# A transformer layer on eight cores: 28 of 32 normalised tiles transposed by DMA instead of by TensorE

## The chip, the cores and the metric

One Trainium2 chip, eight cores. Each core computes one of eight batch elements by itself, with no traffic between cores. The metric is the device time of one execution in microseconds, that of the slowest core; lower is better.

## What is computed

For one core x is 2048 x 1024 in float32. The reference, cut to what matters:

```
h = layernorm(x)
Q, K, V = h @ Wq + bq, h @ Wk + bk, h @ Wv + bv      # 16 heads of 64
S = Q K^T / 8 + mask        # mask: -inf above the diagonal, else -0.25 * log(distance)
x = x + (softmax(S) V) @ Wo + bo
h = layernorm(x)
x = x + h @ Wf + bias       # Wf (1024 x 1024) is built from four small tensors
```

## The kernel before

The rows of x are 16 tiles of 128; four tiles are a chunk of 512 query rows, so there are four chunks. A tile is normalised by VectorE (`norm_apply`, line 710) into one of two places of `xnrot`, in bfloat16 with the rows on the partitions. The projections need it with the features on the partitions. For that TensorE transposes the tile in eight 128x128 passes (line 1044) into one of two PSUM banks (`gp`), and VectorE (line 736) or ScalarE (line 968) reads the bank into `xnT`, which holds one chunk (four places). K and Q groups (line 1057) read all four places, V groups (line 1067) one of them. After the attention the output projection's groups `O` (line 1093) are added to the residual rows (line 773), the sum is normalised again, tiles 16 to 31, transposed in the same way into one of two places of `xn2T`, and read by the feed-forward groups `F` (line 1103), whose result with the bias goes out (line 782).

All eight-pass groups, `T`, `K`, `Q`, `V`, `O` and `F`, share the two banks in turn: a group waits until the group two before it has been read. They fill the gaps of the attention: a step computes the scores of one block of 128 keys for two heads (lines 1118, 1120), ScalarE takes the exponential (line 996), VectorE multiplies by the decay (line 857), TensorE multiplies by V and sums the denominators (lines 1142, 1148). There are 320 steps, more of them in later chunks; six P tiles lie between ScalarE and TensorE.

The order is made before the run: `attention_fill` lists the groups with the step by which each is due, `make_fill` spreads them over the steps, `make_orders` simulates the engines with assumed durations (for example 4.0 us for a store, 5.0 for an x load) and fixes the order in which TensorE, VectorE and ScalarE go through their work. In the list a feed-forward pair follows the output projection of the next tile (lag of one tile):

```
labels = oproj(0)
for i in range(1, 12):
    labels += oproj(i) + ([("T", NT)] if i == 1 else []) + ffn(i - 1) + [("T", NT + i)]
```

What is left when the attention ends is written out by hand (`tail`). SP issues the loads of x, of the residual rows and the stores, in program order. GpSimd issues the weights and adds the two biases by accumulating DMAs (`plus_bo`, line 665, and `plus_bf`, line 671).

Of the kernel before, what the change touches and what calls it, by code (L numbers as in the profile page):

```python
# [22 lines left out]
PR = 6  # L23

# [19 lines left out]

PASSES = {"T": FT, "K": FT, "Q": FT, "V": FT, "N": 4, "B": 1, "O": FT, "F": FT}
# [30 lines left out]
def either(lab):  # L76

    return lab[0] in ("K", "Q") and lab[1] < 3 or lab[0] == "T" and lab[1] < 12


def attention_fill():
# [3 lines left out]
    def due(labels, c, start):  # L85

        for lab in labels:
            lag = {"K": -4, "Q": -4, "N": -2, "B": -1, "T": 0}
            out.append((lab, start + (lab[1] // 2 if lab[0] == "V" else lag[lab[0]])))
# [24 lines left out]
def make_fill():  # L114
# [45 lines left out]
    def choose(j):  # L160

        for x in queue:
            if x[0] not in "NB" and ready(x, j):
                return x
            if x[0] == "Q" and queue[queue.index(x) + 1][0] == "T":
                return None
        return None

    for j in range(n):
# [18 lines left out]
        for x in [x for x in queue if x[0] in "NB" and ready(x, j)][:1 - beside if lab else None]:  # L188
# [27 lines left out]
def make_orders(plan):  # L216
# [15 lines left out]

    for s in plan:
# [4 lines left out]
    for k in pe:  # L238
# [8 lines left out]
        else:  # L247
            _, lab, k0, k1 = k
            what, n = lab[0], lab[1]
            of = {"T": [("A", n)], "K": [("E", ("T", 4 * n + j)) for j in range(4)], "V": [("E", ("T", n))],  # L250
                  "Q": [("E", ("T", 4 * n + 3))], "N": [("SQ", n, 2 * lab[-1]), ("SQ", n, 2 * lab[-1] + 1)],
                  "B": [("BM",) + lab[1:]], "O": [("Z", n // 4 * PAIRS + PAIRS - 1)], "F": [("E", ("T", NT + n)), n == 0 and ("WR", 7)]}[what]
# [4 lines left out]
            if k1 == PASSES[what]:  # L257
                task("end", ("D", lab), 0.0, k)
                more = []
                if what == "T" and n >= NT + 2:  # L260
                    more = [("D", ("F", n - NT - 2, 1))]
                elif what == "Q" and n:
# [24 lines left out]
    for n in range(2 * NT):  # L287
# [4 lines left out]
        task("dve", ("A", n), 0.75, ("R", n), n and ("A", n - 1), n >= 2 and ("D", ("T", n - 2)))  # L292
# [142 lines left out]
def build_program():  # L435
    nc = bass.Bass("TRN2", target_bir_lowering=False, dynamic_dma_scratch_size=8192)
# [15 lines left out]
    with ExitStack() as TOP:  # L452
# [13 lines left out]
        s_bv = [sem("bv_in_a"), sem("bv_in_b")]  # L466
        s_out = [sem("out_slot0"), sem("out_slot1")]
# [32 lines left out]
        xnT, at_xnT = place("xnT", FT * 512, BF16)  # L500
# [32 lines left out]
        xn2T, _ = place("xn2T", 2 * FT * 128, BF16, at=at_xnT + 4096)  # L533
# [7 lines left out]
        xn2Tv = xn2T[:, :].rearrange("p (s a n) -> p s a n", s=2, a=FT)  # L541
# [46 lines left out]
        def _(s):  # L588
            def load_x(n):
                dst, got, _ = x_tile(n)  # L590
                s.dma_start(out=dst, in_=dx[n * 128:(n + 1) * 128, :]).then_inc(got, 16)
# [7 lines left out]
            for n in range(7, NT):  # L599

                s.wait_ge(s_xn, n - 2)
                load_x(n)
            for i in range(NT + 4):
                if i < NT:
                    if i < 3:

                        s.wait_ge(s_xn, NT - 2 + i)
                    elif i == 3:

                        s.wait_ge(s_grp, GROUP_AT[("Q", NCH - 1, PAIRS - 1)] + 1)  # L610
                    else:
                        s.wait_ge(*evicted(("O", i - 4, 1)))
                    s.dma_start(out=res_tile(i), in_=dx[i * 128:(i + 1) * 128, :]).then_inc(s_res[i % 4], 16)
                if i >= 4:
                    t = i - 4
                    for ch in range(2):
                        s.wait_ge(*evicted(("F", t, ch)))
                        o = (t % 2) * 1024 + ch * 512
                        s.dma_start(out=dout[t * 128:(t + 1) * 128, ch * 512:(ch + 1) * 512],
                                    in_=outb[:, o:o + 512]).then_inc(s_out[t % 2], 16)  # L620
# [5 lines left out]
        def _(g):  # L626
# [7 lines left out]
            def load_x(n):  # L634
                dst, got, _ = x_tile(n)
                g.dma_start(out=dst, in_=dx[n * 128:(n + 1) * 128, :]).then_inc(got, 16)
# [46 lines left out]
        def _(v):  # L683
# [20 lines left out]
            def norm_apply(n):  # L704
# [19 lines left out]
            def evict(lab):  # L724
# [3 lines left out]
                if what == "T":  # L728
                    n = lab[1]
                    if n < NT:  # L730
                        dst = xnTv[:, :, (n % 4) * 128:(n % 4 + 1) * 128]
                    else:
                        if n >= NT + 2:
                            v.wait_ge(s_grp, GROUP_AT[("F", n - NT - 2, 1)] + 1)
                        dst = xn2Tv[:, n % 2]
                    v.tensor_copy(dst, ps[:, :].bitcast(BF16).rearrange("p (a n) -> p a n", a=FT)
# [492 lines left out]
```

## Time and profile before

| | us |
|---|---|
| device time, median of 3 runs | 562.12 (561.31 to 563.0) |
| profiled execution, span of the slowest core (7) | 559.8 |
| spans of the eight cores in it | 555.4 to 559.8 |
| TensorE busy in that span | 517.1 (92%) |
| VectorE busy | 461.3 (82%) |
| ScalarE busy | 381.9 (68%) |

The profile gives spans, from a core's first to its last instruction; the profiled execution's whole time is not among its figures, so its span stands for it, 2.3 us below the median of the runs. All rows are those of core 7. TensorE's durations are modelled and overlap in a run of matmuls, so sums of them count more than the time that passes.

### The profile page before, as it was taken

The page shows a single profiled execution, that of the slowest core. Times are in us where ns is not written, and L with a number is a line of the kernel's source. Part 1 is how long each engine was busy: PE and PEld are TensorE (multiplying, and loading weights), DVE is VectorE, ACT ScalarE, POOL GpSimd, SP SyncE. Part 2 cuts the span into 40 slices and gives each one's busy share as a digit, 9 for nine tenths or more (in the row PEclk, how much of TensorE's full clock was granted, in tenths as well). Part 3 has the DMA queues.
Part 4 walks back from the last instruction along what each step waited for, and adds up shares of the span by engine and source line. Part 5 has one row for each costly group of instructions (what it writes and reads, how often), then busy time and mean ns, then how long its engine had stood idle before and what let it go on. Part 6 is the DMA issues. An engine that isn't in the chain of part 4 may idle for free.

```text
span 559.8 us, 16753 instructions; the slowest of 8 cores (555.4 to 559.8 us)
## 1 busy us (share of the span) xinstructions
PE 517.1 (92%) x6096; PEld 241.2 (43%) x6096; DVE 461.3 (82%) x830; ACT 381.9 (68%) x526; POOL 38.3 (7%) x51
## 2 busy tenths in 40 slices
PE   1798989899999999989999999999999999999986
PEld 1334444344443444444444444444545444444442
DVE  5645999999999999887777887887888888888683
ACT  3425776778888879866767777777778777786010
POOL 7000000000000000000000020201101011111110
PEclk9999999999999999989999999999999999999999
DMA  8999231000120000010000089756566666457574
GB/s 200 187 170 253 78 114 39 3 2 2 40 78 2 8 34 1 2 47 33 1 3 2 1 121 185 150 137 148 135 152 152 152 151 141 97 130 171 146 153 150
DMA packets 16479, 52.77 MB, mean 94 GB/s; under 512 B 2000, under 2 KB 2000, under 8 KB 15632
## 3 DMA queue, kind: packets, MB, share of 16 engines
q0 software_dynamic: 7328, 28.05, 27.5%
q1 hardware_dynamic: 9072, 23.65, 12.7%
q8 instruction: 52, 0.85, 0.7%
q14 instruction: 27, 0.22, 0.1%
HBM read 51.69 MB, written 8.39 MB: 107 GB/s over the span
## 4 chain that ended last, share of the span: by engine, by line
PE 69%; DVE 9%; ACT 8%; issue 7%; DMA 5%; DVEq 0%; ACTq 0%; POOLq 0%
PE gp L1057 18%; PE stP L1118 11%; PE pv L1142 10%; PE gp L1093 8%; PE gp L1067 8%; PE gp L1103 8%; ACT PT L996 5%; PE pr L1148 4%; DMA Wo<-wo 3%; PE gp L1044 2%; DMA x<-bfn 1%; DVE stat L700 1%; DVE x L773 1%; DVE V L748 1%; DVE attnT L874 1%
## 5 line engine op out<-in xcount | busy, mean ns | idle before, releaser
L996 ACT ACTIVATE PT<-stP,negc 128x1024 bf16<-128x1024 f32 (+1 forms) x320 | 301.4, 983 | 81.8 <-PE stP L1120 80.1
L857 DVE TENSOR_TENSOR PT<-PT,decay 128x1024 bf16<-128x1024 bf16 (+1 forms) x320 | 190.7, 603 | 35.0 <-ACT PT L996 33.2
L1142 PE MATMUL pv<-PT,V 128*32 128x256 bf16 (+3 forms) x2560 | 101.4, 258 | 1.5 <-DVE PT L857 0.5
L1118 PE MATMUL stP<-QT,KT 64*128 64x512 bf16 (+1 forms) x320 | 94.5, 350 | 5.2 <-ACT PT L996 5.0
L1120 PE MATMUL stP<-QT,KT 64*128 64x512 bf16 (+1 forms) x320 | 95.1, 352 | 0.0
L1148 PE MATMUL pr<-PT,ones 128*32 128x256 bf16 (+3 forms) x1280 | 81.2, 257 | 0.7 <-issue 0.7
L1067 PE MATMUL gp<-Wv,xnT 128*128 128x512 bf16 x256 | 67.3, 385 | 8.6 <-DVE V L748 5.0
L1142 PEld LDWEIGHTS pv<-PT,V 128*32 128x32 bf16 x2560 | 56.7, 96 | 38.2 <-issue 35.9
L1057 PE MATMUL gp<-xnT,Wk 128*128 128x512 bf16 x256 | 66.7, 389 | 2.5 <-ACT xnT L968 2.0
L1057 PE MATMUL gp<-xnT,Wq 128*128 128x512 bf16 x256 | 65.0, 380 | 1.0 <-DVE KT L755 0.9
L1093 PE MATMUL gp<-Wo,attnT 128*128 128x512 bf16 x256 | 63.3, 380 | 2.4 <-DVE x L773 1.7
L1103 PE MATMUL gp<-Wf,xn2T 128*128 128x512 bf16 x256 | 63.6, 380 | 2.0 <-DVE outb L782 1.2
L1118 PEld LDWEIGHTS stP<-QT,KT 64*128 64x128 bf16 x320 | 22.6, 93 | 70.4 <-issue 67.3
L874 DVE TENSOR_TENSOR attnT<-pv,recip 64x512 bf16<-64x512 f32 x64 | 44.0, 687 | 4.8 <-ACT recip L1006 3.9
L1067 PEld LDWEIGHTS gp<-Wv,xnT 128*128 128x128 bf16 x256 | 21.6, 99 | 38.5 <-issue 20.7
L1103 PEld LDWEIGHTS gp<-Wf,xn2T 128*128 128x128 bf16 x256 | 22.8, 97 | 34.0 <-issue 11.4
L1057 PEld LDWEIGHTS gp<-xnT,Wq 128*128 128x128 bf16 x256 | 23.1, 98 | 32.3 <-issue 8.7
L1057 PEld LDWEIGHTS gp<-xnT,Wk 128*128 128x128 bf16 x256 | 22.6, 99 | 33.2 <-issue 12.6
L1093 PEld LDWEIGHTS gp<-Wo,attnT 128*128 128x128 bf16 x256 | 22.0, 97 | 34.4 <-issue 13.8
L1044 PE MATMUL gp<-ident_s,xnrot 128*128 128x128 bf16 x256 | 23.3, 233 | 14.3 <-DVE xnrot L710 13.7
L1148 PEld LDWEIGHTS pr<-PT,ones 128*32 128x32 bf16 x1280 | 34.6, 97 | 1.3 <-issue 0.8
L782 DVE TENSOR_TENSOR outb<-gp,x 128x512 f32<-128x512 f32 x32 | 22.1, 690 | 9.9 <-PE gp L1103 9.3
(71 smaller groups left out, 432.1 us busy)
## 6 DMA issues: line engine op xcount, KB each, us to landing
xrot<-x SPq DMA_DIRECT2D x21, 512.0 KB, 4.5
x<-bfn POOLq DMA_DIRECT2D x16, 512.0 KB, 6.4
out<-outb SPq DMA_DIRECT2D x32, 256.0 KB, 3.3
xrot<-bo POOLq DMA_DIRECT2D x12, 512.0 KB, 5.8
xfirst<-x SPq DMA_DIRECT2D x4, 512.0 KB, 6.2
Wk<-wk POOLq DMA_DIRECT2D x2, 1024.0 KB, 21.3
Wq<-wq POOLq DMA_DIRECT2D x2, 1024.0 KB, 27.0
Wv<-wv POOLq DMA_DIRECT2D x2, 1024.0 KB, 32.6
```

The costliest lines, as they stand in the source:

```text
L857: v.tensor_mul(pt, pt, decay[:, off + no:off + 512].unsqueeze(1).to_broadcast([128, 2, 512 - no])).then_inc(s_pm, 1)
L874: ins = v.tensor_mul(out, pv[x:x + 64, :].rearrange("p (d m q) -> p d m q", d=2, q=64), recip[x:x + 64, :].rearrange("p (m q) -> p m q", q ...
L996: a.activation(p_tile(g, no), st_tile(g, no), AF.Exp, bias=negc[:, c * 8 + p % 2 * 4 + p // 2:][:, 0:1]).then_inc(s_exp, 1)
L1044: ins = t.transpose(ps[:, :].bitcast(BF16)[:, k * 128:(k + 1) * 128], xnrot[:, o + k * 128:o + (k + 1) * 128], ident[:, 0:128])
L1057: ins = t.matmul(ps[:, :], W[:, o:o + 128], xnTv[:, k, :], start=(k == 0), stop=(k == FT - 1))
L1067: ins = t.matmul(ps[:, :], xnTv[:, k, j * 128:(j + 1) * 128], Wv[:, half * 4096 + k * 512:half * 4096 + (k + 1) * 512], start=(k == 0), st ...
L1093: ins = t.matmul(ps[:, :], attnT[:, o + k * 512:o + k * 512 + 128], Wo[:, k * D + ch * 512:k * D + (ch + 1) * 512], start=(k == 0), stop=( ...
L1103: ins = t.matmul(ps[:, :], xn2Tv[:, i % 2, k], Wf[:, k * D + ch * 512:k * D + (ch + 1) * 512], start=(k == 0), stop=(k == FT - 1))
L1118: t.matmul(stP[g % 2][:, no:512], KT[0:64, ks:ks + 128], QT[0:64, qs + no:qs + 512], start=True, stop=True, tile_position=(0, 0))
L1120: t.matmul(stP[g % 2][:, 512 + no:1024], KT[64:128, ks:ks + 128], QT[64:128, qs + no:qs + 512], start=True, stop=True, tile_position=(64, ...
L1142: t.matmul(pv[x:x + 32, half * 256 + no // 2:(half + 1) * 256], V[:, vo + h * 64 + half * 32:vo + h * 64 + half * 32 + 32], p_part(g, h, a ...
L1148: ins = t.matmul(pr[x:x + 32, no // 2:256], ones32[:, :], p_part(g, h, a, no), start=first, stop=last, tile_position=(0, x), skip_group_ch ...
```

## The change

Tiles 0 to 3 are transposed as before. From the fifth tile on (`BY_PE = 4`) SP issues a DMA transpose from `xnrot` into `xnT`, which is now a ring of six places (`XS`), used by the second normalisation as well; `xn2T` goes. A chunk uses places 0 to 3 or 2 to 5 in turn, and in odd chunks the tiles are normalised in the order 2, 3, 0, 1, as `place_of` says, so that two tiles of the next chunk can land while the present one is still read. In even chunks the last V groups come in that order too. The transpose waits for the last reader of its place (`readers`). The feed-forward pair of a tile follows two output projections later instead of one. Per-partition space for the descriptors of GpSimd's DMAs goes from 8192 to 4096 bytes.

```diff
+BY_PE = 4
+XS = 6
+def place_of(n):
+    c, j = divmod(n, 4)
+    return 4 * c + (j + 2 * (c % 2)) % 4
+def slot_of(tile):
+    return tile % 4 + 2 * (tile // 4 % 2)
+def slot2_of(i):
+    return i % XS
+def readers(n):
+    if n < NT:
+        tile = place_of(n)
+        c = tile // 4 - 1
+        before = [4 * c + j for j in range(4) if slot_of(4 * c + j) == slot_of(tile)]
+        if not before:
+            c -= 1
+            before = [4 * c + j for j in range(4) if slot_of(4 * c + j) == slot_of(tile)] if c >= 0 else []
+    else:
+        i = n - NT
+        if i >= XS:
+            return [("F", i - XS, 1)]
+        c = NCH - 1 if slot2_of(i) >= 2 else NCH - 2
+        before = [4 * c + j for j in range(4) if slot_of(4 * c + j) == slot2_of(i)]
+    return [("V", t, h) for t in before for h in range(2)] + ([("K", c, PAIRS - 1), ("Q", c, PAIRS - 1)] if before else [])
...
-        out += [("V", t + j, 1)] + ([("T", t + 4 + j)] if c + 1 < NCH else [])
+        out += [("V", t + (j if c % 2 else (j + 2) % 4), 1)]
...
-    labels = oproj(0)
-    for i in range(1, 12):
-        labels += oproj(i) + ([("T", NT)] if i == 1 else []) + ffn(i - 1) + [("T", NT + i)]
+    labels = oproj(0) + oproj(1)
+    for i in range(2, 12):
+        labels += oproj(i) + ffn(i - 2)
...
-    stretch(fill=whole([("F", 11, 0)]), av=prev)
-    tail = ffn(11)[1:] + oproj(12) + oproj(13) + [("O", 14, 0), ("T", NT + 12), ("O", 14, 1), ("O", 15, 0),
-            ("T", NT + 13), ("O", 15, 1)] + ffn(12) + [("T", NT + 14)] + ffn(13) + [("T", NT + 15)] + ffn(14) + ffn(15)
+    stretch(fill=whole([("F", 10, 0)]), av=prev)
+    tail = (ffn(10)[1:] + ffn(11) + oproj(12) + oproj(13) + oproj(14) + ffn(12) + oproj(15) + ffn(13) + ffn(14)
+            + ffn(15))
...
-        task("dve", ("A", n), 0.75, ("R", n), n and ("A", n - 1), n >= 2 and ("D", ("T", n - 2)))
+        task("dve", ("A", n), 0.75, ("R", n), n and ("A", n - 1),
+             n >= 2 and (("D", ("T", n - 2)) if n - 2 < BY_PE else ("dma", "t", n - 2)))
+        if n >= BY_PE:
+            task("dma", ("dma", "t", n), 3.5, ("A", n), n > BY_PE and ("dma", "t", n - 1), *[("D", lab) for lab in readers(n)])
...
-    nc = bass.Bass("TRN2", target_bir_lowering=False, dynamic_dma_scratch_size=8192)
+    nc = bass.Bass("TRN2", target_bir_lowering=False, dynamic_dma_scratch_size=4096)
...
+            def turn(n):
+                if readers(n):
+                    s.wait_ge(s_grp, max(GROUP_AT[lab] for lab in readers(n)) + 1)
+                s.wait_ge(s_xn, n + 1)
+                s.dma_start_transpose(out=xnT_tile(n), in_=xnrot[:, (n % 2) * 1024:(n % 2 + 1) * 1024]
+                                      ).then_inc(s_tr[n % 2], 16)
...
+            for n in range(BY_PE, NT):
+                if n + 3 < NT:
+                    s.wait_ge(s_xn, n + 1)
+                    load_x(n + 3)
+                turn(n)
...
+            for i in range(4):
+                load_res(i)
+            for i in range(NT):
+                if i + 4 < NT:
+                    load_res(i + 4)
+                turn(NT + i)
+                if 2 <= i < NT - 1:
+                    store(i - 2)
+            for t in range(NT - 3, NT):
+                store(t)
...
-                if n >= 2:
+                if 2 <= n < BY_PE + 2:
                     v.wait_ge(s_grp, GROUP_AT[("T", n - 2)] + 1)
+                elif n >= 2:
+                    v.wait_ge(*turned(n - 2))
...
-                        t.wait_ge(*evicted(("T", 4 * c + 3)))
+                        if c == 0:
+                            t.wait_ge(*evicted(("T", 3)))
+                        else:
+                            t.wait_ge(*turned(4 * c + 2))
+                            t.wait_ge(*turned(4 * c + 3))
...
-                        t.wait_ge(*evicted(("T", NT + i)))
+                        t.wait_ge(*turned(NT + i))
```

## Rows read from the trace of the kernel before

**Rows 1.** The view of the cores: span and mean granted clock.

```profile
core 7: 559.8 us, clock 0.996
```

**Rows 2.** The page's busy times and shares of the span.

```profile
PE 517.1 (92%) x6096; PEld 241.2 (43%) x6096; DVE 461.3 (82%) x830; ACT 381.9 (68%) x526; POOL 38.3 (7%) x51
```

**Rows 3.** The page's chain that ended last, by engine.

```profile
PE 69%; DVE 9%; ACT 8%; issue 7%; DMA 5%; DVEq 0%; ACTq 0%; POOLq 0%
```

**Rows 4.** Stretches: length, PE, PEld, DVE, ACT, POOL busy, PEclk, DMA share, GB/s.

```profile
82.00:140.00 58.00, 55.33 (x628) 24.59 (x626) 56.12 (x109) 43.57 (x73) 0.00 (x0) 1.00 0.05 15
...
339.00:522.00 183.00, 179.12 (x2335) 85.13 (x2334) 153.26 (x263) 138.16 (x174) 20.35 (x24) 1.00 0.63 147
522.00:560.00 38.00, 30.45 (x162) 14.26 (x160) 23.47 (x38) 1.99 (x8) 4.24 (x5) 0.98 0.58 140
```

**Rows 5.** Timeline of TensorE, two neighbours: start, length, what, idle before.

```profile
66.58 0.61 PE L1044 MATMUL gp<-ident_s,xnrot 128*128 128x128 bf16 x8
67.12 0.28 PE L1118 MATMUL stP<-QT,KT 64*128 64x256 bf16 x1
```

**Rows 6.** Groups by line: busy, mean ns | idle before, releasers.

```profile
L857 DVE TENSOR_TENSOR PT<-PT,decay 128x1024 bf16<-128x1024 bf16 (+1 forms) x320 | 190.7, 603 | 35.0 <-ACT PT L996 33.2
...
L736 DVE COPY xn2T<-gp 128x1024 bf16<-128x1024 bf16 x16 | 10.9, 683 | 0.9 <-PE gp L1044 0.9
...
L968 ACT ACTIVATE xnT<-gp 128x1024 bf16<-128x1024 bf16 x9 | 9.2, 1024 | 8.4 <-PE gp L1044 8.3
...
L736 DVE COPY xnT<-gp 128x1024 bf16<-128x1024 bf16 x7 | 4.8, 687 | 0.7 <-PE gp L1044 0.7
```

**Rows 7.** The same view: V, K and feed-forward groups, releasers of their waits.

```profile
L1067 PE MATMUL gp<-Wv,xnT 128*128 128x512 bf16 x256 | 67.3, 385 | 8.6 <-DVE V L748 5.0 <-DVE xnT L736 1.9 <-ACT QT L952 0.5
L1057 PE MATMUL gp<-xnT,Wk 128*128 128x512 bf16 x256 | 66.7, 389 | 2.5 <-ACT xnT L968 2.0 <-DVE QT L764 0.3 <-DVE nrm L768 0.2
...
L1103 PE MATMUL gp<-Wf,xn2T 128*128 128x512 bf16 x256 | 63.6, 380 | 2.0 <-DVE outb L782 1.2 <-DVE xn2T L736 0.8
```

**Rows 8.** Timeline of TensorE at the turn to chunk 1.

```profile
68.16 1.89 PE L1067 MATMUL gp<-Wv,xnT 128*128 128x512 bf16 x8 [0.70 <-DVE V L748]
...
71.87 1.24 PE L1067 MATMUL gp<-Wv,xnT 128*128 128x512 bf16 x5 [0.45 <-ACT xnT L968]
...
81.20 1.89 PE L1057 MATMUL gp<-xnT,Wk 128*128 128x512 bf16 x8 [0.65 <-ACT xnT L968]
```

**Rows 9.** Timeline of TensorE in the tail, behind the last four transposes.

```profile
532.80 3.61 PE L1093 MATMUL gp<-Wo,attnT 128*128 128x512 bf16 x16 [0.98 <-DVE x L773]
...
537.42 1.89 PE L1093 MATMUL gp<-Wo,attnT 128*128 128x512 bf16 x8 [0.56 <-DVE x L773]
...
543.81 3.61 PE L1103 MATMUL gp<-Wf,xn2T 128*128 128x512 bf16 x16 [0.60 <-DVE outb L782]
...
548.47 7.07 PE L1103 MATMUL gp<-Wf,xn2T 128*128 128x512 bf16 x32 [0.60 <-DVE outb L782]
```

**Rows 10.** DMA issues: queue, count, KB each, median us to landing.

```profile
x<-bfn POOLq DMA_DIRECT2D x16, 512.0 KB, 6.4
out<-outb SPq DMA_DIRECT2D x32, 256.0 KB, 3.3
...
xrot<-x SPq DMA_DIRECT2D x21, 512.0 KB, 4.5
```

**Rows 11.** Waits: engine, line, awaited: us in total, times, longest.

```profile
POOL xrot L665 <- DMA xrot<-x: 73.1, 9, 10.8
```

**Rows 12.** Timeline of VectorE in the tail: O(12) added, its statistics, its normalising.

```profile
526.30 0.69 DVE L773 TENSOR_TENSOR x<-gp,xrot 128x512 f32<-128x512 f32 x1 [0.17 <-PE gp L1093]
527.09 0.69 DVE L700 BATCH_NORM_STATS2 stat<-x 128x6 f32<-128x512 f32 x1
...
529.50 0.80 DVE L710 TENSOR_SCALAR xnrot<-x,stat 128x1024 bf16<-128x1024 f32 x1
```

More of the change, by code:

```diff
@@ L76, in either @@
 def either(lab):
-    return lab[0] in ("K", "Q") and lab[1] < 3 or lab[0] == "T" and lab[1] < 12
+    return lab[0] in ("K", "Q") and lab[1] < 3 or lab[0] == "T"
 def attention_fill():
@@ L87, in due @@
         for lab in labels:
[L88 removed]
+            lag = {"K": -4, "Q": -4, "N": -2, "B": -1}
             out.append((lab, start + (lab[1] // 2 if lab[0] == "V" else lag[lab[0]])))
@@ L231, in bank, with turned @@
         return ("E", groups[u - 2]) if u >= 2 else None
+    def turned(n):
+        return ("E", ("T", n)) if n < BY_PE else ("dma", "t", n)
     for s in plan:
@@ L249, in make_orders @@
             what, n = lab[0], lab[1]
-            of = {"T": [("A", n)], "K": [("E", ("T", 4 * n + j)) for j in range(4)], "V": [("E", ("T", n))],
-                  "Q": [("E", ("T", 4 * n + 3))], "N": [("SQ", n, 2 * lab[-1]), ("SQ", n, 2 * lab[-1] + 1)],
-                  "B": [("BM",) + lab[1:]], "O": [("Z", n // 4 * PAIRS + PAIRS - 1)], "F": [("E", ("T", NT + n)), n == 0 and ("WR", 7)]}[what]
+            of = {"T": [("A", n)], "K": [turned(4 * n + j) for j in range(4)] if what == "K" else [],
+                  "V": [turned(turn_of(n))] if what == "V" else [],
+                  "Q": [turned(4 * n + 3)] if what == "Q" else [], "N": [("SQ", n, 2 * lab[-1]), ("SQ", n, 2 * lab[-1] + 1)],
+                  "B": [("BM",) + lab[1:]], "O": [("Z", n // 4 * PAIRS + PAIRS - 1)], "F": [turned(NT + n), n == 0 and ("WR", 7)]}[what]
             of += [("dma", "w" + what.lower() + "ab"[(lab[2] // 4 if what in "KQ" else lab[2])])] if (
@@ L259, in make_orders @@
                 more = []
-                if what == "T" and n >= NT + 2:
-                    more = [("D", ("F", n - NT - 2, 1))]
-                elif what == "Q" and n:
+                if what == "Q" and n:
                     more = [("S", last[(n - 1) * PAIRS + lab[2]])]
@@ L499, in build_program @@
         QT, _ = place("QT", QR * 512, BF16)
-        xnT, at_xnT = place("xnT", FT * 512, BF16)
+        xnT, _ = place("xnT", FT * XS * 128, BF16)
         PT, _ = place("PT", PR * 1024, BF16)
@@ L540, in build_program, with turned, xnT_tile @@
         xnTv = xnT[:, :].rearrange("p (a n) -> p a n", a=FT)
-        xn2Tv = xn2T[:, :].rearrange("p (s a n) -> p s a n", s=2, a=FT)
+        def turned(n):
+            return s_tr[n % 2], 16 * ((n - BY_PE) // 2 + 1)
+        def xnT_tile(n):
+            o = 128 * (slot_of(place_of(n)) if n < NT else slot2_of(n - NT))
+            return xnTv[:, :, o:o + 128]
         def bank(lab):
@@ L590, in load_x @@
                 dst, got, _ = x_tile(n)
-                s.dma_start(out=dst, in_=dx[n * 128:(n + 1) * 128, :]).then_inc(got, 16)
+                row = place_of(n) * 128
+                s.dma_start(out=dst, in_=dx[row:row + 128, :]).then_inc(got, 16)
+            def turn(n):
[4 more added lines that the diff above has]
+                                      ).then_inc(s_tr[n % 2], 16)
             load_x(0)
@@ L598, in _, with load_res, store @@
             s.dma_start(out=cols[:, :], in_=dcols).then_inc(s_cols, 16)
[L599 to L620, printed above, removed]
+            for n in range(BY_PE, NT):
[3 more added lines that the diff above has]
+                turn(n)
+            def load_res(i):
+                if i < 3:
+                    s.wait_ge(s_xn, NT - 2 + i)
+                elif i == 3:
+                    s.wait_ge(s_grp, GROUP_AT[("Q", NCH - 1, PAIRS - 1)] + 1)
+                else:
+                    s.wait_ge(*evicted(("O", i - 4, 1)))
+                s.dma_start(out=res_tile(i), in_=dx[i * 128:(i + 1) * 128, :]).then_inc(s_res[i % 4], 16)
+            def store(t):
+                for ch in range(2):
+                    s.wait_ge(*evicted(("F", t, ch)))
+                    o = (t % 2) * 1024 + ch * 512
+                    s.dma_start(out=dout[t * 128:(t + 1) * 128, ch * 512:(ch + 1) * 512],
+                                in_=outb[:, o:o + 512]).then_inc(s_out[t % 2], 16)
+            for i in range(4):
[8 more added lines that the diff above has]
+                store(t)
             s.wait_ge(s_out[0], 16 * NT)
@@ L635, in load_x @@
                 dst, got, _ = x_tile(n)
-                g.dma_start(out=dst, in_=dx[n * 128:(n + 1) * 128, :]).then_inc(got, 16)
+                row = place_of(n) * 128
+                g.dma_start(out=dst, in_=dx[row:row + 128, :]).then_inc(got, 16)
             g.iota(B1[:, :], [[1, DEC_W]], base=-384, channel_multiplier=-1,
```

39 lines of the change are left out of this document (15 added, 24 removed).

## The prediction

> **What bounds the kernel now.** I read first the view of the cores: the slowest is core 7 with a span of 559.8 us at the full granted clock [rows 1]. The program's three times have a median of 562.12 us, so 2.3 us lie around the span; the sum below is made against 559.8 and moved up by 2.3 at the end. Then the page's busy times: TensorE is busy 92% of the span, VectorE 82%, ScalarE 68% [rows 2]. Then the chain that ended last, since shares of busy time mix stages: 69% of it is TensorE and 7% its issue, so 76% of the end is set by the order of TensorE's work; VectorE and ScalarE hold 17% [rows 3]. Then the stretches: TensorE is busy 55.33 of 58 us in the first part and 179.12 of 183 us where the output projection and the feed-forward groups fill the attention steps; only in the tail (30.45 of 38) is there air. VectorE is the second bound, 56.12 of 58 us in the early stretch, but only 153.26 of 183 later [rows 4]. So work taken off TensorE should shorten the span almost one for one in the middle, provided VectorE is eased too in the early part.
>
> **What the change removes.** Of 32 transposed tiles 28 leave TensorE. Every tile is eight 128x128 passes. Their modelled durations (219 ns and more) overlap, so I take the distance to the next instruction: the eight passes start at 66.58 and the next scores at 67.12, 0.54 us [rows 5]. 28 x 0.54 = 15.1 us of TensorE.
>
> The 28 bank readings go too: 16 of the later tiles on VectorE at 683 ns, and of the 16 early ones (7 on VectorE at 687 ns, 9 on ScalarE at 1024 ns) all but four [rows 6]. That is at least 16 x 0.683 = 10.9 us of VectorE, none of it on the path by itself. In the early stretch ScalarE, freed of some five readings, can take K and Q readings over, so VectorE, which was at 97% there, is eased about as much as TensorE.
>
> A transposed tile also holds one of only two banks for a short group, and the next group waits for its reading. The waits named after such a reading are 1.9 us before V groups, 0.8 us before feed-forward groups, and 0.65 us before the first K group of chunk 1 (the 2.0 us of that row hold the start of the program too, which stays) [rows 7, 8]: 3.35 us. In the tail, behind the last four transposes, TensorE waits 0.98, 0.56, 0.60 and 0.60 us for a bank that a group of usual length would have covered [rows 9]: 2.74 us. Together 6.1 us.
>
> **What it adds.** A DMA transpose of 256 KB within SBUF, 28 times, on SP's queue. The trace has none; call its time from the normalised tile to the landed one T. From below: a plain store of the same 256 KB from the same queue lands in 3.3 us. Next row up: an x load of 512 KB, 4.5 us; an accumulating load of 512 KB, 6.4 us [rows 10]. The far end: GpSimd waited up to 10.8 us for one residual load in the busy second half [rows 11]. I take 4.5: twice the plain store's bytes, for a tile that is both read from and written to SBUF in 128-element runs and that meets other traffic in the second half.
>
> The Trainium skill has two rules here that disagree. "VectorE: DVE Perf Modes", sections "The three transpose paths" and "Rules for kernel authors", advises TensorE wherever PSUM will do as the destination and gives 1309 ns for one 128x128 block by DMA against 390 on TensorE; eight such blocks in a row would be an estimated 10.5 us, and the sum below would come to 578. "Advanced Engine Details and Errata", section "X-Bar Transpose (TRN2)", says that a transposing DMA is as fast as a regular one; with the store's 3.3 us the sum would come to 545. The trace has no transposing DMA, so no run here shows either.
>
> *Who waits for T.* (1) The tail. F(12) now follows O(12) with O(13) and O(14) between, F(15) follows O(15) with F(13) and F(14) between: four groups of cover each, 7.07 us by the last 32 matmuls. From the end of O(12) (about 526.1) to its normalised tile (530.30) the trace shows 4.2 us [rows 9, 12]. So each of these two places waits 4.2 + T - 7.07 = T - 2.9; twice that is 0.8 us for T = 3.3, 3.2 for 4.5, 15.8 for 10.8. F(13) and F(14) have six groups and wait for nothing below T = 6.
>
> (2) The turn of a chunk. K(c+1, 0) waits for tiles whose places come free after the second of four V groups; two V groups with their attention steps lie between. V groups start 3.71 us apart, 3.2 without the transposed tile [rows 8], so 6.3 us are covered; beyond that, T - 6.3 once (later chunks have more steps between).
>
> (3) VectorE's own queue. The normalising of tile n waits until tile n-2 has left its place, now for the DMA and not for TensorE. Behind it stand the decay multiplies, 320 of 603 ns [rows 6], which TensorE's attn-V passes need. The order is planned with 3.5 us for a transpose, so each of the ten tiles 6 to 15 can stop VectorE by at most T - 3.5, in a stretch where it was 97% busy. Normalising is put late and six P tiles lie between the engines, so I count a fifth of that: 2 x (T - 3.5), which is 0 at 3.3, 2.0 at 4.5, 14.6 at 10.8. The sixteen later tiles have a whole tile's time between and count nothing; without it they would price like the early ten.
>
> SP's order: a transpose that waits for its readers holds back the next x load, residual load or store. The x load could not go earlier, since its slot opens with the same chain of normalised tiles; the stores and residual loads stand behind a tile that precedes them in TensorE's order. Nothing, unless T exceeds the cover above. The biases through GpSimd gain a tile's time by the larger lag. The halved descriptor space and the changed order of rows act while GpSimd has nothing else to issue: nothing, at worst a later weight half.
>
> **The sum.** Of the 15.1 us I let 76% reach the end, the chain's share of TensorE and its issue [rows 3]: 11.5. Plus 6.1 of waits, less 3.2 in the tail, less 2.0 on VectorE: 12.4. 559.8 - 12.4 = 547.4, and 2.3 around it gives **550 us**. At T = 3.3 with all 15.1 realised: 15.1 + 6.1 - 0.8 = 20.4, **542**. At T = 10.8: 17.6 - 15.8 - 14.6 - 4.5 = -17, **579**. The gain is used up where 2(T - 2.9) + 2(T - 3.5) + (T - 6.3) = 17.6, at T = 7.3.
>
> **The rivals.**
> *The DMA is as quick as a store and TensorE bounds throughout*: 542. For it: the DMA engines are nearly idle early (0.05), and TensorE's 179.12 of 183 us. Against: 24% of the chain is not TensorE.
> *Another engine takes the end*: the scores' banks are released by the exponentials and VectorE is at 97% early, so the 15.1 us turn into waits for those two. With none realised 6.1 - 5.2 = 0.9 is left, 561; with half, 554; I put it at 558. Against: in the second half ScalarE and VectorE have a fifth of their time free.
> *Slower: the transpose lands late*, from T = 7.3. Its places are F(12) and F(15), where nothing else is left to run, and VectorE's queue ahead of the decay multiplies; 562 to 579, at T = 8.5 568. For it: DMA shares of 0.63 and 0.58 in the last two stretches, against 0.05 early [rows 4], and the 10.8 us row. Against: in the first half that traffic is absent. (The advice in the Trainium skill, "VectorE: DVE Perf Modes", "Rules for kernel authors", to transpose on TensorE, would come true in this way.)
>
> **Chances.** Forecast 0.52, quick DMA 0.16, another engine 0.14 (0.06 faster, 0.08 within 0.3%, which is about what a measurement of this kernel can tell from no change), late transposes 0.18. So faster 0.74, same 0.08, slower 0.18. The range 541 to 564 takes in the first three and the late case up to T = 7.7, and leaves out about 0.17. The forecast's own range is 546 to 554.
>
> **What would show it.** Right: line 1044 shrinks to 32 passes; TensorE's busy time falls by about 15 us; the DMA issues list transposes landing at 3.3 to 6 us; in the tail two waits of 1 to 2 us before F(12) and F(15) in place of four of 0.6 to 1.0; VectorE's normalising waits for the transposing DMA only briefly. Wrong: long waits of the decay multiplies or of K(1,0) on that DMA; a tail longer than the 38 us shown; a granted clock that falls where TensorE stands; or TensorE's busy time down by 15 us with its waits for the exponentials up by as much.

## The result, and the profile after

The changed kernel takes 600.63 us (median of five, 592.18 to 607.85) against 562.66 (561.31 to 564.66): ratio 1.061 [1.052, 1.069], slower by some 34 us. The forecast was 550, its range 541 to 564. Ratios are of undisturbed runs alone, here two of the changed kernel's five, so they need not equal the ratio of two medians. The profiled execution is core 2 with a span of 590.6 us; the eight cores lie between 560.3 and 590.6.

The page of the changed kernel: busy times, the chain that ended last, then packets and the two large queues (packets, MB, share of 16 engines).

```profile
PE 498.5 (84%) x5784; PEld 231.4 (39%) x5872; DVE 450.0 (76%) x809; ACT 375.5 (64%) x519; POOL 38.6 (7%) x51
...
DMA packets 46046, 60.09 MB, mean 102 GB/s; under 512 B 31568, under 2 KB 31568, under 8 KB 45200
...
q0 software_dynamic: 7328, 28.05, 29.3%
q1 hardware_dynamic: 38640, 30.99, 28.6%
...
PE 48%; DMA 13%; ACT 12%; issue 11%; DVE 11%; SPq 4%; ACTq 0%; DVEq 0%; another core or an unknown queue 0%
```

The page of the kernel before, its packets and q1:

```profile
DMA packets 16479, 52.77 MB, mean 94 GB/s; under 512 B 2000, under 2 KB 2000, under 8 KB 15632
...
q1 hardware_dynamic: 9072, 23.65, 12.7%
```

TensorE and its issue hold 59% of the chain, 76% before [rows 3]. DMA has gone from 5% to 13%, and SP's queue, which had no share, holds 4%. A transposed tile adds (31568 - 2000)/28 = 1056 packets under 512 B, 1024 of them of 256 B. q1 took 71.1 us of all engines before (12.7% of 559.8) and takes 168.9 now (28.6% of 590.6): with the 7.3 MB of the tiles came more engine time than the other 23.65 MB of that queue had taken.

The DMA issues of the changed kernel (KB each, median us to landing):

```profile
x<-bfn POOLq DMA_DIRECT2D x16, 512.0 KB, 11.4
out<-outb SPq DMA_DIRECT2D x32, 256.0 KB, 10.0
xrot<-bo POOLq DMA_DIRECT2D x12, 512.0 KB, 17.0
```

The view by source line of its transposes: issue in ns, who waited, landing.

```profile
L650 SPq DMA_TRANSPOSE xnT<-xnrot x28: 1231/1236/14292, 55.5 to 573.1; - x28
...
  PE gp L1171: 17.3, 6
  PE gp L1123: 0.5, 1
...
DMA to landing us min/median/max: 3.0/6.4/28.8
```

The output projection's bias before:

```profile
xrot<-bo POOLq DMA_DIRECT2D x12, 512.0 KB, 5.8
```

Stores land in 10.0 us and the feed-forward's bias in 11.4, against 3.3 and 6.4 in [rows 10]; the output projection's bias takes 17.0, 5.8 before. The twelve transposes of the first 340 us land in 3.0 to 6.5, median 4.3: close to the 4.5 assumed. The sixteen later ones take 3.1 to 28.8, median 11.2. Feed-forward groups (L1171, line 1103 before) wait 17.3 us for them; K groups at the chunk's turn (L1123) only 0.5.

Stretches of the changed kernel, columns as in [rows 4]:

```profile
82.00:140.00 58.00, 53.12 (x698) 24.84 (x707) 56.44 (x109) 46.10 (x76) 0.00 (x0) 1.00 0.15 38
339.00:400.00 61.00, 58.04 (x758) 27.65 (x770) 51.79 (x91) 46.82 (x60) 6.80 (x8) 1.00 1.07 148
400.00:460.00 60.00, 42.73 (x516) 19.31 (x515) 33.83 (x58) 32.57 (x40) 6.02 (x7) 0.89 1.19 153
460.00:522.00 62.00, 59.43 (x774) 28.56 (x775) 51.93 (x89) 49.25 (x62) 6.88 (x8) 1.00 0.76 168
522.00:592.00 70.00, 43.55 (x263) 18.84 (x266) 28.23 (x47) 6.02 (x16) 5.14 (x6) 0.90 0.83 124
```

Two of these stretches in the kernel before:

```profile
339.00:400.00 61.00, 59.42 (x777) 28.07 (x778) 52.28 (x92) 46.61 (x60) 6.75 (x8) 1.00 0.65 148
400.00:460.00 60.00, 59.13 (x781) 28.15 (x777) 51.02 (x87) 46.86 (x58) 6.82 (x8) 1.00 0.64 150
```

The reading that matters most: at the same 148 to 153 GB/s the DMA engines' share goes from 0.65 to 1.07 and 1.19 (it counts the time that packets took, their waiting too, and so can pass 1). From 400 to 460 us TensorE then does 42.73 us of work in place of 59.13.

The last exponentials, in the timeline of ScalarE, before and after (start, length):

```profile
516.23 1.05 ACT L996 ACTIVATE PT<-stP,negc 128x512 bf16<-128x512 f32 x2 [1.08 <-PE stP L1120]
...
523.37 2.09 ACT L1057 ACTIVATE PT<-stP,negc 128x768 bf16<-128x768 f32 x3
```

They end the attention at 517.3 us before and at 525.5 now: 8.2 us of the loss. From there to the end pass 65.1 us in place of 42.5: the other 22.6.

The timeline of SP's queue in that stretch, of the changed kernel (start, length, what):

```profile
390.59 14.29 SPq L650 DMA_TRANSPOSE xnT<-xnrot  x1
404.98 3.80 SPq L680 DMA_DIRECT2D out<-outb  x2
...
422.86 12.91 SPq L650 DMA_TRANSPOSE xnT<-xnrot  x1
435.87 1.00 SPq L680 DMA_DIRECT2D out<-outb  x2
```

The timeline of its TensorE in the tail, with the idle time before each entry:

```profile
537.52 10.52 PE L1160 MATMUL gp<-Wo,attnT 128*128 128x512 bf16 x47 [2.84 <-DVE outb L850]
548.51 3.61 PE L1171 MATMUL gp<-Wf,xnT 128*128 128x512 bf16 x16 [0.47 <-DMA xnT<-xnrot]
558.89 1.87 PE L1160 MATMUL gp<-Wo,attnT 128*128 128x512 bf16 x4 [6.77 <-DVE outb L850]
...
577.66 5.14 PE L1171 MATMUL gp<-Wf,xnT 128*128 128x512 bf16 x16 [8.63 <-DMA xnT<-xnrot]
583.83 3.61 PE L1171 MATMUL gp<-Wf,xnT 128*128 128x512 bf16 x15 [1.03 <-DMA xnT<-xnrot]
```

The issue of a transpose, 1.24 us as a rule, is held for 14.29 and 12.91, and stores go out behind it. In the tail TensorE stands 2.84 and 6.77 us for a bank whose reader (L850, line 782 before) waits for an output buffer still being stored, and 8.63 us for F(14)'s tile: 18.2 of the 22.6 us. From late in the last two of these waits on, from 556.9 to 563.7 and from 573.9 to 580.8 us, the granted clock is at the lower of its two levels (1.2 of 2.4 GHz). F(14)'s sixteen passes, which begin in the second of these stretches, take 5.14 us in place of 3.61.

**What a transpose takes of the engines.** The packets of the traces tell more than the shares. On the profiled core the 256-B packets of the transposes have a median of 18 ns, as those of the plain copy in k1 below. But 1250 of the 28672 take over 100 ns, up to 9.7 us, and hold 51.8 of the 86.7 us (of all 16 engines) that the transposes take; of k1's 28672, four do.

Sixteen of the 28 transposes cost 1.2 to 1.7 us of all engines, some of these in the second half; the dearest costs 10.7. On all eight cores there are 224: of the 151 with no packet of a store or of GpSimd's queue (the biases, for a first tile the weights) in flight during their first 1.4 us, 25 cost over 2 us, and their median is 1.35; of the 73 that start among such packets, 62 do, and their median is 4.25. k1's copies cost 1.1 to 1.3 us, all 224 of them. Three stretches of the changed kernel show it: a transpose alone in the first half, one alone in the second, and one among other transfers.

```profile
245.00:247.00 2.00, 2.00 (x52) 1.30 (x50) 1.43 (x4) 1.83 (x2) 0.00 (x0) 1.00 0.68 131
483.00:485.00 2.00, 1.84 (x55) 1.20 (x55) 1.10 (x4) 1.18 (x3) 1.40 (x2) 1.00 0.70 139
436.00:451.00 15.00, 9.78 (x120) 4.63 (x121) 4.00 (x6) 5.79 (x7) 1.72 (x2) 0.84 1.24 110
```

0.68 and 0.70 of 2 us are 1.4 us; 1.24 of 15 us are 18.6, of which the tile's packets hold 10.7. So the transposing DMA is not dear in itself; it mostly becomes so where it meets other transfers. Whether the biases or the stores do it, and whether a long packet holds the engine or only waits, no run here shows. The long packets hold 24.3 us on core 1, whose span is 560.3, and 51.8 and 52.9 on cores 2 and 3, at 590.6 and 588.9; core 6, with 47.5 at 569.9, fits least.

### The profile page after: what moved, and what is told of

The parts are those of the page before. It is cut to its first block, busy times and chain, and to the rows that moved or that the text cites. A ratio compares the mean times of both kernels' runs of the same rounds, so it can differ in the third digit from the quotient of the medians.

```text
span 590.6 us, 16176 instructions; the slowest of 8 cores (560.3 to 590.6 us)
## 1 busy us (share of the span) xinstructions
PE 498.5 (84%) x5784; PEld 231.4 (39%) x5872; DVE 450.0 (76%) x809; ACT 375.5 (64%) x519; POOL 38.6 (7%) x51
## 2 busy tenths in 40 slices
DMA packets 46046, 60.09 MB, mean 102 GB/s; under 512 B 31568, under 2 KB 31568, under 8 KB 45200
## 3 DMA queue, kind: packets, MB, share of 16 engines
q1 hardware_dynamic: 38640, 30.99, 28.6%
## 4 chain that ended last, share of the span: by engine, by line
PE 48%; DMA 13%; ACT 12%; issue 11%; DVE 11%; SPq 4%; ACTq 0%; DVEq 0%; another core or an unknown queue 0%
PE gp L1123 14%; ACT PT L1057 9%; PE stP L1186 8%; DMA xnT<-xnrot 7%; PE pv L1210 7%; PE gp L1160 5%; PE gp L1134 5%; DMA out<-outb 5%; PE gp L1171 4%; SPq L650 3%; PE pr L1216 3%; DVE PT L925 2%; DVE xnrot L785 1%; DVE attnT L942 1%; DMA xfirst<-x 1%
## 5 line engine op out<-in xcount | busy, mean ns | idle before, releaser
L1186 PE MATMUL stP<-QT,KT 64*128 64x512 bf16 (+1 forms) x320 | 97.1, 351 | 18.0 <-ACT PT L1057 9.8
L1188 PE MATMUL stP<-QT,KT 64*128 64x512 bf16 (+1 forms) x320 | 97.8, 353 | 0.0
L1171 PE MATMUL gp<-Wf,xnT 128*128 128x512 bf16 x241 | 61.2, 389 | 19.9 <-DMA xnT<-xnrot 17.3
L1123 PE MATMUL gp<-xnT,Wk 128*128 128x512 bf16 x244 | 66.3, 394 | 4.5 <-ACT xnT L1029 1.4
L1134 PE MATMUL gp<-Wv,xnT 128*128 128x512 bf16 x234 | 60.8, 380 | 9.6 <-DVE V L816 6.1
L1123 PE MATMUL gp<-xnT,Wq 128*128 128x512 bf16 x236 | 61.5, 380 | 3.8 <-issue 1.7
L1186 PEld LDWEIGHTS stP<-QT,KT 64*128 64x128 bf16 x320 | 24.7, 93 | 92.0 <-issue 90.6
L850 DVE TENSOR_TENSOR outb<-gp,x 128x512 f32<-128x512 f32 x32 | 21.9, 689 | 42.3 <-DMA out<-outb 31.2
L1171 PEld LDWEIGHTS gp<-Wf,xnT 128*128 128x128 bf16 x256 | 23.4, 99 | 50.9 <-issue 29.6
L1160 PEld LDWEIGHTS gp<-Wo,attnT 128*128 128x128 bf16 x256 | 23.6, 101 | 47.5 <-issue 28.4
L988 ACT ACTIVATE stat<-stat,cst 128x1 f32<-128x1 f32 x32 | 9.2, 288 | 43.9 <-DVE stat L775 43.8
L1123 PEld LDWEIGHTS gp<-xnT,Wk 128*128 128x128 bf16 x256 | 23.2, 100 | 34.9 <-issue 15.3
L1123 PEld LDWEIGHTS gp<-xnT,Wq 128*128 128x128 bf16 x256 | 22.2, 97 | 31.2 <-issue 10.5
## 6 DMA issues: line engine op xcount, KB each, us to landing
x<-bfn POOLq DMA_DIRECT2D x16, 512.0 KB, 11.4
```

The costliest lines, as they stand in the source:

```text
L850: v.tensor_add(outb[:, o:o + 512], ps[:, :], x2_tile(i)[:, ch * 512:(ch + 1) * 512]).then_inc(s_evd, 1)
L1123: ins = t.matmul(ps[:, :], W[:, o:o + 128], x[:, k, :], start=(k == 0), stop=(k == FT - 1))
L1134: ins = t.matmul(ps[:, :], x[:, k, :], Wv[:, half * 4096 + k * 512:half * 4096 + (k + 1) * 512], start=(k == 0), stop=(k == FT - 1))
L1160: ins = t.matmul(ps[:, :], attnT[:, o + k * 512:o + k * 512 + 128], Wo[:, k * D + ch * 512:k * D + (ch + 1) * 512], start=(k == 0), stop=( ...
L1171: ins = t.matmul(ps[:, :], x[:, k, :], Wf[:, k * D + ch * 512:k * D + (ch + 1) * 512], start=(k == 0), stop=(k == FT - 1))
L1186: t.matmul(stP[g % 2][:, no:512], KT[0:64, ks:ks + 128], QT[0:64, qs + no:qs + 512], start=True, stop=True, tile_position=(0, 0))
```

## The experiments

Theory A: the moves take so much of the 16 DMA engines' time that, beside the biases' accumulating DMAs, everything in the second half lands late. A1 puts this down to the number of 256-B packets, A2 to the transposing itself, which takes the engines several times what the bytes would. Theory B: SP's order, since stores stand behind transposes that wait and issue slowly. No further kernel with a transposing DMA was run: plain copies of the same 256 KB from place to place, cut into runs of 256, 64 or 32 B, stand for it. They can show what engine time costs this kernel, not how the transposing DMA comes to take it. All kernels but k12 are edits of the changed kernel; each ratio is to the kernel before on the same chip.

| kernel | ratio | 95% |
|---|---|---|
| k2_no_move | 0.978 | [0.970, 0.987] |
| k1_copy (256 B) | 0.995 | [0.991, 0.999] |
| k3_copy_store_first | 1.001 | [0.997, 1.004] |
| k4_copy64 | 1.037 | [1.032, 1.043] |
| k13_copy32 | 1.131 | [1.122, 1.140] |
| k5_copy64_no_bias | 0.995 | [0.993, 0.997] |
| k8_no_move_no_bias | 0.974 | [0.972, 0.977] |
| k9_copy64_store_first | 1.041 | [1.037, 1.046] |
| k10_copy64_bf_late | 1.032 | [1.027, 1.038] |
| k6_copy64_late | 1.044 | [1.038, 1.050] |
| k7_copy64_early | 1.010 | [1.007, 1.014] |
| k11_copy64_tail_pe | 1.017 | [1.011, 1.023] |
| k12_before_extra | 1.010 | [1.006, 1.013] |
| k15_early_no_move | 0.995 | [0.991, 0.998] |
| k14_lag_alone | 1.015 | [1.009, 1.021] |

**The move and its dose.** k1 replaces the transpose by a copy, k2 leaves it out, k4 cuts the copy into four.

```diff
 # k1
-                s.dma_start_transpose(out=xnT_tile(n), in_=xnrot[:, (n % 2) * 1024:(n % 2 + 1) * 1024]
...
+                s.dma_start(out=xnT_tile(n), in_=xnrot[:, (n % 2) * 1024:(n % 2 + 1) * 1024].rearrange(
+                    "p (a n) -> p a n", a=FT)).then_inc(s_tr[n % 2], 16)
 # k2: a tile counts as landed when it is normalised
-            return s_tr[n % 2], 16 * ((n - BY_PE) // 2 + 1)
+            return s_xn, n + 1
...
-                turn(n)
...
-                turn(NT + i)
 # k4 (k13: steps of 16)
...
+                x = xnrot[:, (n % 2) * 1024:(n % 2 + 1) * 1024].rearrange("p (a n) -> p a n", a=FT)
+                for j in range(0, 128, 32):
+                    s.dma_start(out=xnT_tile(n)[:, :, j:j + 32], in_=x[:, :, j:j + 32]).then_inc(s_tr[n % 2], 16)
```

> The changed kernel with each of the 28 transposing DMAs replaced by a plain copy of the same 256 KB between the same places, in the same 1024 runs of 256 bytes, from the same queue at the same point (the transposition is left out). Theory A1 (the second half is over-committed by the number of 256-byte packets): 590 to 605 us, stores landing in 8 us or more. Theory A2 (the transposing itself costs the engines several times what the bytes cost): stores land in 3 to 5 us, 545 to 560 us. Theory B (stores stand behind the transposes in SP's order, whatever these cost): the tail still waits for the stores of tiles 10 and 11, 570 to 585 us.

> The changed kernel with the 28 transposing DMAs left out; their waits pass as soon as the tile is normalised, so the feature-major tiles are stale. This is the ceiling: TensorE's and the readings' part of the change with a transfer that costs nothing. The forecast's own sum at a free transfer: 15.1 x 0.76 + 6.1 = 17.6 us less, about 545; if all is realised 541. Rival (another engine takes the end): 553 to 561 us.

> As k1_copy with four copies of 64-byte runs for each tile, so the same bytes in four times as many packets. Theory A1: worse than the changed kernel, 610 us or more. Theory A2: the time rises with what the engines spend on a tile; where a tile lands in about 4.3 us early, as the transposing one did, 585 to 610 us as the changed kernel. Theory B: as k1_copy, within 5 us.

> As k4_copy64 with eight copies of 32-byte runs for each tile: the same bytes at a higher price for the engines. The packets' time on SP's queue, less the 12.7% of the kernel before, was 1.3 us of all engines per tile with 256-byte runs (ratio 0.995), 2.9 with 64-byte runs (1.037), 2.4 to 3.5 with the transposing DMA (1.061). Theory A (the time follows the engines' time per tile): with 4 us or more, ratio 1.06 or more. If the transposing DMA's loss has a part of its own beyond the engines' time: this kernel at 3.5 us or more stays below 1.05.

The page's queue q1 of k2 (packets, MB, share of 16 engines):

```profile
q1 hardware_dynamic: 9072, 23.65, 12.7%
```

The same of k1:

```profile
q1 hardware_dynamic: 38192, 30.99, 19.2%
```

Of k4:

```profile
q1 hardware_dynamic: 125552, 31.00, 25.9%
```

Of k13:

```profile
q1 hardware_dynamic: 242032, 31.00, 30.2%
```

Share times span, less k2's 70.4 us (12.7% of 554.6), over 28 gives what one moved tile takes of all 16 engines: 1.33 us for k1 (span 560.7), 2.88 for k4 (582.9), 4.36 for k13 (637.2). The ratios rise with it: 0.978 with none, 0.995, 1.037, 1.131. But something else rises too. The timelines of SP's queue in the quiet first half, one tile each of k1, k4 and k13:

```profile
148.69 0.60 SPq L650 DMA_DIRECT2D xnT<-xnrot  x1
...
154.96 2.73 SPq L652 DMA_DIRECT2D xnT<-xnrot  x4
...
163.36 6.89 SPq L652 DMA_DIRECT2D xnT<-xnrot  x8
```

One, four and eight issues hold SP for 0.60, 2.73 and 6.89 us, so that a tile cut small lands later even where the engines are nearly idle. The series does not tell what a tile costs by engine time and what by landing late; for k4 the kernels without biases do, below. The transposing DMA took 3.52 by the same sum on core 2 (28.6% of 590.6) and 2.41 on core 1, the quickest (24.6% of 560.3). Between k4's and k13's points a straight line gives 1.077 at 3.52; the ratio was 1.061. From k1 to k4 it gives 1.024 at 2.41, where core 1, with its 560.3 us, lost next to nothing. So the copies' line is no price list for the transposing DMA.

A1 falls: the same bytes in as few packets from the same queue at the same point (k1) cost little. From k1's 0.995 to 1.061 nothing differs but the transposing, which therefore carries some 37 us. A2, that the transposing itself costs the engines several times what the bytes cost, holds only where the transposes meet other transfers: alone they cost a median of 1.35 us against k1's 1.16 by their packets. Whether the held issue on SP adds a part of its own stays open.

The way of the loss differs as well. In the changed kernel VectorE waits 31.2 us for stores; in k4 it waits for none, and TensorE's waits are for tiles, 21.8 us ahead of the feed-forward groups.

```profile
DVE outb L850 <- DMA out<-outb: 31.2, 6, 7.7
```

**The biases.** k5 and k8 are k4 and k2 without the 32 accumulating bias DMAs and the waits for them.

```diff
-            for i in range(4):
-                plus_bo(i)
-            for i in range(NT):
-                plus_bf(i)
-                if i + 4 < NT:
-                    plus_bo(i + 4)
...
```

> k4_copy64 (four plain copies in 64-byte runs in place of each transposing DMA) without the 32 accumulating DMAs of the biases (left out; the biases are zero here). Theory A (the engines are over-committed in the second half by what the tile's move costs them on top of the rest): the loss of k4_copy64 goes, 552 to 562 us, ratio 0.98 to 0.995. Theory L (the landing time in itself, or the order on SP's queue, costs, whatever else is moved): 575 us or more, ratio above 1.02.

> The control of k5: k2_no_move (tiles not moved at all) without the biases' DMAs. Theory A: these DMAs cost nothing where no tile is moved, so within 1% of k2_no_move, ratio 0.97 to 0.985. If the biases' traffic costs by itself: 0.96 or less, and k5 has to be read against that.

Without moves the bias DMAs cost 0.4%, which the intervals hardly tell from nothing (0.978 and 0.974); with the 64-B copies they cost 4.2% (1.037 and 0.995). The loss against the kernel before needs both; of what the copies cost against no move, 5.9%, the 2.1% from 0.974 to 0.995 stay without the biases. Copies still take (25.2% x 558.2 - 70.4)/28 = 2.51 us each without the biases, so most of the 2.88 is their own time and not waiting behind others. So A holds for the greater part of what k4's copies cost; the 2.1% can be engine time or the later landing. For the transposing DMA, most of whose time is long packets, the pair with and without biases was not run.

**The order.** k3 and k9 (k1 and k4) issue the store ahead of the move; k10 is k4 with the feed-forward's bias started when the tile has landed, for the theory that the two, released by the same tile, hold each other up (a convoy).

```diff
 # k3, k9
+                if 2 <= i < NT - 2:
+                    store(i - 2)
                 turn(NT + i)
-                if 2 <= i < NT - 1:
+                if i == NT - 2:
                     store(i - 2)
 # k10
-                g.wait_ge(s_xn, NT + i + 1)
+                g.wait_ge(*turned(NT + i))
```

> As k1_copy, and in SP's order the stores of tile i-2 go ahead of the copy of tile 16+i. Theory B: 10 us or more faster than k1_copy. Theories A1 and A2: within 3 us of k1_copy.

> k4_copy64 (ratio to the kernel before 1.037) with the stores of tile i-2 ahead of the copies of tile 16+i in SP's order. Theory A (over-committed engines): within 1%, ratio 1.027 to 1.047. Theory B (stores behind the copies in SP's order hurt once the copies are slow): 1.015 or less.

> k4_copy64 with the feed-forward bias's accumulating DMA of a tile issued when the tile's copies have landed, not when the tile is normalised, so that the two do not start together. Traffic is the same. Theory V (convoy: the tile's move is slow because the 512 KB accumulating load starts in the same instant): the copies land in 2 to 4 us in the second half too, ratio 1.015 or less. Theory A (too much for the engines in whatever order): 1.03 or more.

Neither order helps: 1.001 against 0.995, 1.041 against 1.037. B falls at both doses of copies. In k10 the wait only moves. A wait of k4 (engine, line, awaited: us, times, longest):

```profile
PE gp L1172 <- DMA xnT<-xnrot: 21.8, 5, 6.5
```

Two waits of k10:

```profile
DVE outb L851 <- DMA x<-bfn: 28.1, 5, 8.8
...
PE gp L1172 <- DMA xnT<-xnrot: 11.0, 3, 4.9
```

Half of the wait for the tile has gone, and VectorE, which did not wait for the bias in k4, waits 28.1 us for it. So a convoy is not the cause of the copies' loss. Neither order nor convoy is settled by this for the transposing DMA, whose packets are long just where it meets biases and stores.

**The place.** k6 moves only tiles 16 to 31 in 64-B runs, k7 only 4 to 15, k11 all but the last four; the rest is on TensorE.

```diff
-BY_PE = 4
+BY_DMA = range(16, 32)    # k6; k7: range(4, 16), with the lag of before; k11: range(4, 28)
...
```

> Tiles 0 to 15 on TensorE, tiles 16 to 31 by the four 64-byte-run copies, with the changed kernel's lag, tail and order on SP. Theory A: the loss is in the second half, 578 to 592 us. Rival C (the early tiles cost too, through VectorE's normalising and the turn of the chunks): 565 to 572 us.

> Tiles 4 to 15 by the four 64-byte-run copies, the others on TensorE, with the lag, the tail and the order on SP of the kernel before for the second half. Theory A: a gain of some 6 us, 556 to 561 us, ratio 0.985 to 0.995. Rival C: no gain or a loss, ratio 1.00 or more.

> k4_copy64 with the last four tiles, 28 to 31, on TensorE again in the tail's order of the kernel before (the feed-forward lag in the attention stays two). The tail of k4_copy64 lasts 63 us from the last exponential to the end, that of k2_no_move 47. If the tail is the main place (step 1 of the forecast's list, T - 2.9 twice, only with a longer T): some 15 us less, ratio 1.00 to 1.015. If the waits within the attention weigh as much: 1.02 or more.

The late tiles alone lose all of it (1.044, k14's lag below included). The early ones should have gained by A and lost 1.0%: 173 exponentials begun by 322 us, 178 in the kernel before. So the quiet half is not free for such copies either, though the engines' share is only 0.25 from 82 to 140 us; that the four issues, and not the engines, cost there is likely but was not run apart. This overstates the transposing DMA, though: the changed kernel had begun 183 by then, k2 182. By 440 us it was at 262 to k2's 266, by 500 at 300 to 312.

With the last four tiles back on TensorE 1.037 becomes 1.017, between the two expectations: the tail is worth about 2%. Of what is left, one wait stands in k11's timeline of TensorE ahead of F(11), for the last tile that is still copied:

```profile
528.76 5.13 PE L1181 MATMUL gp<-Wf,xnT 128*128 128x512 bf16 x16 [6.76 <-DMA xnT<-xnrot]
```

**Traffic without a waiter.** k12 is the kernel before with sixteen copies that nobody needs in the second half, 64-B runs from `Wf` to a spare buffer.

```diff
+                    s.wait_ge(s_xn, NT + t + 1)
...
+                    for j in range(0, 128, 32):
+                        s.dma_start(out=extra[:, :].rearrange("p (a n) -> p a n", a=FT)[:, :, j:j + 32],
+                                    in_=Wf[:, 0:1024].rearrange("p (a n) -> p a n", a=FT)[:, :, j:j + 32]).then_inc(s_extra, 16)
...
```

> The kernel before, with the traffic alone added: after each of the tiles 16 to 31 is normalised SP issues four copies of 64-byte runs, 256 KB, from Wf to a scratch place that nobody reads. Theory A in its strong form (the added packets slow the stores and biases until TensorE waits for these): ratio 1.015 or more. Theory L (what costs is the wait for the moved tile itself, which lands late among the other transfers): 0.997 to 1.008.

The same dose late costs 1.0%, between the two expectations, when nobody waits for it and 4.4% when TensorE does (k6). The two differ in the lag as well, which by itself costs 1.5% (k14, below), and k6 has sixteen transposes less on TensorE. If the parts add, k6's loss is 1.5% lag, 1.0% delay of others' traffic, and 1.9% by which waiting for the copied tiles outweighs what the freed TensorE gains.

**The ceiling and the lag.** k15 leaves out the moves of tiles 4 to 15 and has the rest as before, the lag included. k14 keeps all 32 transposes on TensorE and changes the ring, the order and the lag.

```diff
 # k15
+BY_DMA = range(4, 16)
...
-                turn(n)
 # k14
+BY_DMA = range(16, 16)
...
-        labels += oproj(i) + ffn(i - 2)
+        labels += oproj(i) + [("T", NT + i - 1)] + ffn(i - 2)
...
```

> Tiles 4 to 15 not moved (stale, their wait passes when the tile is normalised), tiles 16 to 31 on TensorE with the lag and tail of the kernel before: the ceiling of the early part. By the forecast 12 x 0.54 x 0.76 plus some 2 us of waits, 6 to 8 us, ratio 0.985 to 0.99. Rival (VectorE, 97% busy there, keeps the gain): 0.995 to 1.002.

> The ring of six places, the order of the tiles and the lag of two alone, all 32 tiles transposed by TensorE. Both theories: no transfer is added, so 0.995 to 1.003, the lag buying at most the odd wait for a bias. If the lag or the new order costs by itself: 1.005 or more, and that part of the loss is not the DMA's.

Freed of twelve early transposes the kernel gains 0.5% only. Its early stretch and one of TensorE's waits say why:

```profile
82.00:140.00 58.00, 54.86 (x708) 24.70 (x706) 56.45 (x109) 46.21 (x77) 0.00 (x0) 1.00 0.13 38
...
PE gp L1164 <- DMA Wo<-wo: 4.5, 1, 4.5
```

VectorE is busy 56.45 of 58 us and does 109 instructions, as before [rows 4], which limits the gain. What is gained, 3 exponentials by 322 us (181 begun to 178), is gone by 380 (217 to 220): the weights of the output projection have not landed, and TensorE stands 4.5 us for them, 0.3 before. A kernel with the transposing DMA for the early tiles alone, for which this is the ceiling, was not tried. k14 went the way of the second of its expectations: 1.5% slower. Its last exponential ends at 517.9, as before (517.3), and 46.2 us follow, not 42.5. Those 3.7 us are one feed-forward pair, which the larger lag leaves to the tail (16 passes take 3.61 us), and the attention does not end earlier for it. That is most of the 4.3 us between the spans (564.1 and 559.8); the rest of the 1.5% was not resolved. No kernel that was run beats both with all of its work in it.

## Why the prediction was wrong

**The step that failed** is "What it adds": one T of 4.5 us for all 28 tiles, taken as a latency from rows of other transfers, and nothing for what the transposes do to those other transfers. The runs showed a T of 4.3 us in the first half and a median of 11.2, up to 28.8, in the second, with stores at 10.0 us instead of 3.3; packets of the transposing DMA that take 18 ns as a rule take up to 9.7 us there. That it is the transposing, and not the bytes, their packets, the order or the lag, is shown by k1, which shares all of these with the changed kernel and stands at 0.995; why the packets are long beside biases and stores stays open.

A price in engine time would not have given the warning. The plain transfers of SP's queue took 12.7% of 559.8 us over 23.65 MB, 3.0 us a MB or 0.8 us for 256 KB. A tile of the second half comes every 14 us or so, with some 9 of them in use (0.63 in [rows 4]); 0.8, or the 1.35 that an undisturbed transpose takes, would bring that to 10. What the rows did show, and the prediction used only to give the late rival its chance, is that in 0.63 of that time the transposes would meet other transfers, for which no row gave the T of a transpose.

**The late rival** had the mechanism, the tail and the sign, but not the places: F(12) waited 0.47 us and F(15) 1.03, while F(14), which was to wait "for nothing below T = 6", waited 8.63. Its price was too small, 562 to 579: its T ended at 10.8, below the median of the second half, and it let only the transpose be late. The stores became late too: 2.84 and 6.77 us of the tail came through them. A stretch inside the attention lost 16.4 us of TensorE's work (59.13 - 42.73), where the prediction counted nothing for the later tiles; the attention as a whole ended 8.2 us later.

**"SP's order: nothing"** is wrong in what the trace shows, since stores did go out late behind held transposes. k3 and k9 show that the order costs nothing with copies; with the transposing DMA no other order was run.

**What it removes** came out larger than what reached the end: 17.6 us by the sum, 12.2 by k2 (0.0216 x 565.58, with an interval of 7.6 to 16.9). Of the difference 3.7 us are a price that the prediction put at nothing, the feed-forward's lag, which lengthens the tail (k14). In the early half the gain is small, through VectorE and then the wait for the output projection's weights (k15).

**What held.** T where the engines are idle (4.3 against 4.5), though no run tests the reason given for it, twice a plain store's bytes; the turn of a chunk (0.5 us); VectorE's queue, where no wait of the normalising for the transposing DMA of any size is found; the clock that falls where TensorE stands, named among the signs of being wrong.

The Trainium skill advises TensorE over the DMA for such a transpose ("VectorE: DVE Perf Modes", "Rules for kernel authors"), and the outcome agrees, though not by its figure: eight blocks of one DMA land in 3.0 to 6.5 us early on, not in the 10.5 estimated from that page. The Trainium skill's page "Advanced Engine Details and Errata", "X-Bar Transpose (TRN2)", calls a transposing DMA as fast as a regular one; where the engines are idle the landing agrees (3.0 us at the least, a store 3.3), and nearly so the engines' time (1.35 us against 1.16 for k1's copy of the same bytes); beside biases and stores it does not (a median of 4.25).

## What to carry to other kernels

Give a DMA two prices: when it lands, and what it takes of the 16 engines. The second is read from a queue's share of the span over its bytes, for transfers cut into runs of the same length; the share holds waiting too, so look at the packets, or at short stretches with the transfer alone, before you call it the transfer's own. Neither price, read where the engines are idle, held for a transposing DMA in a stretch where they are busy for half of the time: ask there which transfers it will meet, and which of the others (stores, biases, loads) come late with it. A plain copy put in its place (k1) tells the cost of the bytes from that of the transposing. A larger lag has a price too: what it moves past the last attention step lengthens the tail by as much.

## What the runs showed of the hardware

The time of a copy within SBUF goes by the length of its runs: 256 KB take 1.33, 2.88 and 4.36 us of all engines in runs of 256, 64 and 32 B, by the queue's share. A transposing DMA of nearly as many packets as the 256-B copy (1056; the copy has (31120 - 2000)/28 = 1040) takes a median of 1.35 us by its packets when it runs alone, k1's copy 1.16; among packets of GpSimd's DMAs and of stores it takes a median of 4.25 and up to 11.5, through packets of up to 11 us where the median is 18 ns. Its issue holds SP for 1.24 us, and up to 14.29 where the engines are full. An engines' share above 1 (1.07 and 1.19) at the 148 to 153 GB/s of before was the plainest sign that transfers were waiting for each other.
